# Keys' sums formed from the normalised rows, the value weights applied once, and sixteen table blocks ahead of the keys

**Profile.** One profiled execution on the slowest core, in us unless ns is written; L12 is line 12 of the kernel. 1 busy time (PEld: TensorE's weight loads), 2 busy tenths in 40 slices (PEclk: granted clock), 3 DMA queues, 4 the chain that ended last, 5 costly groups with the idle time before them and its releaser, 6 DMA issues.

```text
span 2191.1 us, 29836 instructions
## 1 busy us (share of the span) xinstructions
PE 1226.6 (56%) x6606; PEld 935.7 (43%) x6607; DVE 1014.0 (46%) x3546; ACT 356.4 (16%) x1165; POOL 800.2 (37%) x851
## 2 busy tenths in 40 slices
PE   2488769956565446364554464644464455444663
PEld 2377648844443335243343343433343334333442
DVE  6888999602443334333343333433333334333347
ACT  2735425411100001010100100100010010000110
POOL 0000014333553534534544444453543533535410
PEclk9599879977777778777786777877787777777885
DMA  7002002112221222222222222222222222222203
GB/s 166 1 2 76 1 17 60 53 57 63 80 79 55 81 62 74 78 59 71 78 64 69 75 64 67 77 77 62 77 67 62 79 63 64 77 61 78 64 22 117
DMA packets 81194, 142.34 MB, mean 65 GB/s; under 512 B 30709, under 2 KB 53483, under 8 KB 80519
## 3 DMA queue, kind: packets, MB, share of 16 engines
q0 software_dynamic: 37536, 102.55, 16.2%
q1 hardware_dynamic: 28554, 24.55, 4.2%
q10 hardware_dynamic: 15054, 14.65, 2.3%
HBM read 126.43 MB, written 12.80 MB: 64 GB/s over the span
## 4 chain that ended last, share of the span: by engine, by line
another core or an unknown queue 37%; PE 22%; issue 19%; DVE 10%; ACT 4%; SPq 4%; DMA 2%; ACTq 1%; DVEq 0%
PE bank L807 8%; PE bank L759 3%; SPq L336 2%; PE bank L688 2%; PE bank L696 2%; PE bank L699 2%; DMA bg_t<-in_L_mix_bg 2%; ACT keyB L552 2%; DVE big_t L899 1%; PE bank L782 1%; DVE keyA L971 1%; DVE keyB L971 1%; DVE keyB L970 1%; PE bank L706 1%
## 5 line engine op out<-in xcount | busy, mean ns | idle before, releaser
L402 POOL DMA_INDIRECT gath<-table,idx_stage x782 | 747.3, 956 | 924.7 <-SPq L338 632.2
L807 PE MATMUL bank<-w_sb,keyB 128*125 128x256 f32 x800 | 288.0, 536 | 583.8 <-ACT keyB L552 583.8
L1146 DVE TENSOR_SCALAR onehot<-iota_b,row_of,minus_row 128x128 bf16 x880 | 250.8, 318 | 603.2 <-issue 448.2
L807 PEld LDWEIGHTS bank<-w_sb,keyB 128*125 128x125 f32 x800 | 217.4, 279 | 658.8 <-ACT keyB L552 608.6
L759 PE MATMUL bank<-gath,onehot 128*128 x880 | 249.7, 396 | 124.5 <-SPq L335 78.8
L552 ACT ACTIVATE keyB<-bank,b_sb 128x125 f32<-128x125 f32 x400 | 108.3, 380 | 801.6 <-remote 763.5
L797 PE MATMUL bank<-vv,w_sb 128*128 128x125 f32 x1600 | 208.3, 287 | 48.1 <-issue 47.0
L797 PEld LDWEIGHTS bank<-vv,w_sb 128*128 128x128 f32 x1600 | 197.6, 203 | 38.9 <-issue 35.7
L759 PEld LDWEIGHTS bank<-gath,onehot 128*128 x880 | 85.3, 97 | 282.5 <-issue 205.1
L386 POOL TENSOR_TENSOR parts<-h_s,parts 125x256 f16<-125x256 f32 x50 | 48.0, 966 | 321.1 <-ACT parts L509 320.7
L1176 DVE SCALAR_TENSOR_TENSOR WT<-bank,norm,WT 125x256 f32<-125x256 f32 x50 | 24.2, 484 | 294.0 <-ACT WT L560 173.7
(11 more groups left out here) (263 smaller groups left out, 1595.4 us busy)
## 6 DMA issues: line engine op xcount, KB each, us to landing
gath<-table,idx_stage POOLq DMA_INDIRECT x782
parts<-table ACTq DMA_DIRECT2D x50, 125.0 KB
h_s<-in_x ACTq DMA_DIRECT2D x50, 125.0 KB
big_g<-in_x SPq DMA_DIRECT2D x5, 1120.0 KB
table<-parts SPq DMA_DIRECT2D x50, 112.0 KB
out<-big_g SPq DMA_DIRECT2D x10, 560.0 KB
w_sb<-in_L_ffn_w SPq DMA_DIRECT2D x2, 1024.0 KB
big_t<-w_sb SPq DMA_DIRECT2D x2, 1000.0 KB, 6.1
```

The lines of the kernel that those rows point to most:

```text
L402: g.indirect_dma_start(out=gath[:, j, :], out_offset=None, in_=table[:, :], in_offset=bass.IndirectOffsetOnAxis(ap=idx_stage[:, j:j + 1], ...
L807: last = t.matmul(bank[7][0:P, 0:C], hid[:, k, :], w2_sb[:, k, :], start=k == 0, stop=k == HC - 1)
L1146: last = nc.vector.tensor_scalar(onehot_g[:, slots, u * 128:(u + 1) * 128].rearrange("p a r -> p (a r)"), iota_b[:, :], row_of[:, bass.ds( ...
```

**Starting point.**

- median of 3 runs: 2193.26 us (2180.86 to 2194.26)
- the profiled execution: 2192.86 us, span 2191.1 us
- busy: TensorE, VectorE, ScalarE, GpSimd: 1226.6, 1014.0, 356.4, 800.2 us
- first table block's matmuls begin: 291.65 us
- keys' row ready, first key matmul: 311.10 us, TensorE idle 11.42 us before it
- 330 to 410 us: TensorE busy in all 80 us, granted clock 1.00
- 450 to 460 us: TensorE, ScalarE and VectorE busy 0.00 us, GpSimd 8 gathers
- ScalarE in 430 to 475, waits put down to "remote": 34.4 us in 3 waits
- one gather, time on GpSimd: 956 ns, with 0.30 us between two
- GpSimd's idle time before gathers, what ended it: 924.7 us, 632.2 of it SyncE's release of a ring block
- ScalarE, 125x256 fp32 from SBUF to SBUF (L459): 597 ns

**Task.**

```python
xn = layernorm(x)
# graph part
h = norm * (xn @ W.T + bias)
agg = segment_sum(h[cols], rows) + h
# linear attention: softmax of the keys over all rows, per column
q, k, v = split(xn @ Wqkv)                      # 8 heads of 32 columns
k = softmax(k, axis=rows)
context = einsum('nhd,nhv->hdv', k, v)
out = einsum('nhd,hdv->nhv', q, context)
mix = out * gate(xn) @ Wproj + bproj
# feed-forward
x1 = x + norm * agg + mix
y = gelu(layernorm(x1) @ w1 + b1) @ w2 + b2     # kept for the selected rows
```

**Modification.** The values are not formed. ScalarE makes the normalised rows again from x, which SyncE loads from DRAM window by window into two buffers, and TensorE sums exp(keys) transposed times the normalised rows (128 by 256 per half, and the column of ones). After the last window, the sums are copied, transposed and multiplied once with the value weights. The loops' order changes too: sixteen table blocks run before the first key window, in two groups of eight, and the sorted keys are transposed in key window 35. The release of the ring's last blocks waits for the product with the value weights. SyncE issues the table stores and the x loads in one program order, ahead of the wait for the indices.

```diff
@@ -58,7 +58,8 @@
 KMAX_AT = PEEK * (NPAIR - 1 - PEEK_FROM) + 8
 HELD = 16
 HIST_AT = (6, 14)
-KEYS_AT = 27
+KEYS_AT = 35
+MAINS_FIRST = (8, 16)
 LEADS = (4, 9, 16)
 XCH = 10
 NXL = NW // XCH
@@ -190,8 +191,11 @@
         rows_h = sb("rows_h", [65, C], BF16)
         row_part = Wg1_in[0:1, :, :].rearrange("p a c -> p (a c)").bitcast(BF16)
         ek = xn
-        vv_all = sb("vv", [128, 2, 2, 129])
-        vv = vv_all[0:P, :, :, :]
+        vv_all = sb("vv", [128, 2, C + 2])
+        x_n = vv_all[0:P, :, :]
+        x_raw = W_in[0:P, :, :]
+        key_sums = Wqc
+        key_sums_t = W_in
         rden = sb("rden", [128, 2])
         ctxn = lnb_wide
         xt = h_s
@@ -205,7 +209,7 @@
         x1 = keyA[0:P, 1 * C:2 * C]
         z = keyA[0:P, 2 * C:3 * C]
         zw = keyA[0:P, 3 * C:4 * C]
-        zT = vv_all[:, :, :, :].rearrange("p a b n -> p (a b n)")[:, 0:2 * P].rearrange("p (c n) -> p c n", c=2)
+        zT = vv_all[:, :, :].rearrange("p a n -> p (a n)")[:, 0:2 * P].rearrange("p (c n) -> p c n", c=2)
         hid = keyB[:, 0:HC * P].rearrange("p (k n) -> p k n", k=HC)
         mv2 = sb("mv2", [P, 2])
         rs2 = sb("rs2", [P, 3])
@@ -227,10 +231,11 @@
 
         s = {n: sem("s_" + n) for n in names}
         s_slot = [sem(f"s_slot{j}") for j in range(NB)]
+        s_xr = [sem(f"s_xr{j}") for j in range(2)]
         s_hself = [sem(f"s_hself{j}") for j in range(2)]
         s_xt = [sem(f"s_xt{j}") for j in range(2)]
         s_tab = [sem(f"s_tab{j}") for j in range(NPARTS)]
@@ -314,11 +319,27 @@
             sp.wait_ge(s["due"], 1)
             sp.wait_ge(s["gate"], NW)
             sp.dma_start(due_row[0:1, :].rearrange("a (i k) -> a i k", k=ROUND), visits_due[0:NROUND, :]).then_inc(s["duerow"], 16)
-            for m in range(NW):
+            def table_rows(m):
                 n = m % NPARTS
                 sp.wait_ge(s["split"], m + 1)
                 for lo, hi in row_parts:
                     sp.dma_start(tab_v[lo:hi, m, :], parts[lo:hi, n, :, :].rearrange("p a c -> p (a c)")).then_inc(s_tab[n], 16)
+
+            def x_rows(m):
+                if m >= 2:
+                    sp.wait_ge(s["xnr"], m - 1)
+                sp.dma_start(x_raw[:, m % 2, :], x_v[:, m, :]).then_inc(s_xr[m % 2], 16)
+
+            x_rows(0)
+            x_rows(1)
+            for n in range(MAINS_FIRST[1]):
+                table_rows(n)
+            for m in range(NW):
+                for n in range(MAINS_FIRST[1] + 2 * m, MAINS_FIRST[1] + 2 * m + 2):
+                    if n < NW:
+                        table_rows(n)
+                if m + 2 < NW:
+                    x_rows(m + 2)
 
             sp.wait_ge(s["tabs"], 2)
             sp.sem_inc(s["freed"], ROUND - LAG)
@@ -359,7 +380,7 @@
             g.memset(ident[:, :], 0.0).then_inc(s["const"], 1)
             g.memset(ones[:, :], 1.0).then_inc(s["const"], 1)
             g.memset(zeros[:, :], 0.0).then_inc(s["const"], 1)
-            g.memset(vv_all[:, :, :, 128:129], 1.0).then_inc(s["const"], 1)
+            g.memset(vv_all[:, :, C:C + 1], 1.0).then_inc(s["const"], 1)
             g.wait_ge(s["const"], 6)
             g.affine_select(out=ident[:, :], in_=ident[:, :], compare_op=ALU.not_equal, fill=1.0, base=0,
                             pattern=[[-1, 128]], channel_multiplier=1).then_inc(s["const2"], 1)
@@ -394,7 +415,7 @@
                     g.wait_ge(s_idx[part], i * 16 + 16)
                     for k in range(lo, hi):
                         if k == ROUND - 6 // GROUP:
-                            g.wait_ge(s["ctxd"], 1)
+                            g.wait_ge(s["vdone"], 1)
 
                         g.wait_ge(s["freed"], i * ROUND + (k + 1))
                         g.sem_inc(s["issued"], 1)
@@ -511,25 +532,33 @@
 
             def exponents(m):
                 j = m % 2
-                a.wait_ge(s["kv"], m + 1)
+                a.wait_ge(s_xr[j], m // 2 * 16 + 16)
                 if m >= 2:
                     a.wait_ge(s["ctxp"], m - 1)
+                a.activation(x_n[:, j, 0:C], x_raw[:, j, :], ACT.Identity, bias=nmr[:, m:m + 1],
+                             scale=rstd[:, m:m + 1]).then_inc(s["xnr"], 1)
+                a.wait_ge(s["kv"], m + 1)
                 a.activation(ek[:, j, :], bank[4 + j][0:P, 0:C], ACT.Exp).then_inc(s["ekv"], 1)
-                a.activation(vv[:, j, :, 0:128], bank[4 + j][0:P, C:2 * C].rearrange("p (h n) -> p h n", h=2),
-                             ACT.Copy).then_inc(s["ekv"], 1)
 
             a.wait_ge(s["normd"], 1)
-            h_out(0)
+            for n in range(0, MAINS_FIRST[0]):
+                h_out(n)
             a.wait_ge(s["kmt"], 1)
             a.activation(row_f[:, :], bank[3][0:1, C:2 * C], ACT.Copy, scale=-1.0).then_inc(s["kmx"], 1)
             a.activation(table_of[:, :], zeros[0:P, 0:1], ACT.Exp)
-            h_out(1)
+            for n in range(*MAINS_FIRST):
+                h_out(n)
             for m in range(NW):
                 exponents(m)
-                for n in (2 * m + 2, 2 * m + 3):
+                for n in range(MAINS_FIRST[1] + 2 * m, MAINS_FIRST[1] + 2 * m + 2):
                     if n < NW:
                         h_out(n)
 
+            a.wait_ge(s["ctxp"], NW)
+            for half in range(2):
+                a.activation(key_sums[:, half, :], bank[6 + half][:, 0:C], ACT.Copy).then_inc(s["sumcp"], 1)
+            a.wait_ge(s["sumtp"], 1)
+            a.activation(key_sums_t[:, :, :], bank[4][:, :].rearrange("p (c n) -> p c n", c=2), ACT.Copy).then_inc(s["sumtc"], 1)
             for n in range(NPARTS):
                 a.wait_ge(s_tab[n], tab_landed(NW, n))
 
@@ -688,37 +717,35 @@
                     t.matmul(bank[j][0:P, 0:C], xnT[:, m, c, :], WT[:, c, :], start=c == 0, stop=False)
                 t.matmul(bank[j][0:P, 0:C], ones_b[:, 0:P], rows_h[:, :], start=False, stop=True).then_inc(s["main"], 1)
 
-            def keys_values(m):
+            def keys_of(m):
                 j = m % 2
                 if m >= 2:
-                    t.wait_ge(s["ekv"], 2 * (m - 1))
+                    t.wait_ge(s["ekv"], m - 1)
                 for c in range(2):
                     t.matmul(bank[4 + j][0:P, 0:C], xnT[:, m, c, :], qkv[:, c, C:2 * C], start=c == 0, stop=False)
-                t.matmul(bank[4 + j][0:P, 0:C], ones_b[:, 0:P], rows_b[:, :], start=False, stop=True)
-                for c in range(2):
-                    last = t.matmul(bank[4 + j][0:P, C:2 * C], xnT[:, m, c, :], qkv[:, c, 2 * C:3 * C], start=c == 0, stop=c == 1)
-                last.then_inc(s["kv"], 1)
+                t.matmul(bank[4 + j][0:P, 0:C], ones_b[:, 0:P], rows_b[:, :], start=False, stop=True).then_inc(s["kv"], 1)
 
             def contexts(m):
                 j = m % 2
-                t.wait_ge(s["ekv"], 2 * m + 2)
+                t.wait_ge(s["xnr"], m + 1)
+                t.wait_ge(s["ekv"], m + 1)
                 for half in range(2):
-                    last = t.matmul(bank[6 + half][:, 0:129], ek[:, j, half * 128:(half + 1) * 128], vv[:, j, half, :],
-                                    start=False, stop=False, skip_group_check=True)
+                    last = t.matmul(bank[6 + half][:, 0:C + 1], ek[:, j, half * 128:(half + 1) * 128], x_n[:, j, 0:C + 1],
+                                    start=m == 0, stop=m == NW - 1, skip_group_check=True)
                 last.then_inc(s["ctxp"], 1)
 
             t.wait_ge(s["xstore"], NW)
             t.wait_ge(s["moved"], 32)
             t.wait_ge(s["rowsh"], 1)
-            main(0)
-            main(1)
+            for n in range(0, MAINS_FIRST[0]):
+                main(n)
             t.wait_ge(s["kmaxd"], NPAIR + 1)
             for half in range(2):
                 last = t.transpose(bank[3][0:1, C + half * 128:C + (half + 1) * 128], kmax[:, half:half + 1], ident[:, :])
             last.then_inc(s["kmt"], 1)
             t.wait_ge(s["gate"], NW)
-            for half in range(2):
-                t.matmul(bank[6 + half][:, 0:129], ident[:, :], zeros[:, 0:129], start=True, stop=False, skip_group_check=True)
+            for n in range(*MAINS_FIRST):
+                main(n)
             t.wait_ge(s["kmr"], 1)
             for m in range(NW):
                 if m == KEYS_AT:
@@ -727,16 +754,26 @@
                         last = t.transpose(bank[2 + b // 4][:, (b % 4) * 128:(b % 4 + 1) * 128],
                                            sorted_keys[:, b * 128:(b + 1) * 128], ident[:, :])
                     last.then_inc(s["keyp"], 1)
-                keys_values(m)
+                keys_of(m)
                 if m:
                     contexts(m - 1)
-                for n in (2 * m + 2, 2 * m + 3):
+                for n in range(MAINS_FIRST[1] + 2 * m, MAINS_FIRST[1] + 2 * m + 2):
                     if n < NW:
                         main(n)
             contexts(NW - 1)
+            t.wait_ge(s["sumcp"], 2)
+            for c in range(2):
+                for half in range(2):
```

(19 more changed lines are left out.)

**Estimate beforehand.** TensorE was taken to set the time in the key windows. The context ending near 451 instead of 508 us and Wqc some 55 us sooner, less a few us given back, gave 2142 us, range 2118 to 2172.

**Effect.** Change in run time: -0.95%.

The changed kernel took 2167.81 us (median of 17 runs), the kernel before, in runs beside it, 2189.51 us. The ratio is 0.9905, with a 95% interval of 0.988 to 0.9929: about 21 us, where the forecast of 2142 us meant some 50. The time lies inside the stated range; the gain was missed. One of the 17 runs, 2394.33 us at a lower granted clock, is a slow one and does not enter the ratio. The profiled execution has a span of 2159.5 us, against 2191.1 before.

The account below looks back on a forecast made before the run.

Parts of the forecast that it names:

- the term for the first window: Main loop's first window: its 16 gathers at 1.25 us run to about 467, Wqc at about 475, some 55 us sooner.
- the larger part: Key windows: gathers start only near 445, so ScalarE's standstill beside them, 34.4 us in all, mostly goes.
- the end of the context: After the last key window: windows end near 447, the tail of transposes and value products near 451, against 508 before.
- the sixteen blocks ahead: Before the first key window: 16 blocks at 1.7 us each from 292, bringing that window to about 321, against 311.
- the arithmetic: TensorE's passes in key windows: each window falls by about 0.45 us, to 3.8 with blocks and 1.85 without.
- The way to the other side: Key windows: late x rows make each nearly 5 us, gathers start at 560, about 2240 us; slower by over 1%, 0.07.
- The loop behind: Main loop: waits more for TensorE's chain than for gathers, keeps its pace; a few us given back.

**Why the prediction was right in kind and wrong in size.**

**The main cause.** The change ends the attention's context (VectorE's reciprocals of the denominators) 56.7 us sooner, at 452.1 instead of 508.8 us, but the first window of the main loop gives 30 us of it back. From there to Wqc, the attention's folded weights, which need the first window's sums out of the way on TensorE, it takes 51 us instead of 21. It does so because the gathers now flow back to back, one per 1.25 us, just while SyncE has to report each block's arrival to TensorE, and in such a flow SyncE's instructions, of 0.02 to 0.26 us in the median, take about 0.70 us each. From the fourth on, blocks reach TensorE 8 to 10 us apart, although their data moves at the gathers' pace (107 GB/s). What is left, 26 us at Wqc, is of the size of the measured gain, about 21 us or 0.95%.

**The step that failed** is the term for the first window: its 16 gathers, at 1.25 us each, were to run to about 467 and Wqc was to come at about 475. The gathers kept to it; Wqc came at 503.3. The prediction had seen that ScalarE stood still for 34.4 us while gathers flowed, took it for a loss that ends when the key windows are out of the way, and asked of no other engine whether it would stand in the same flow: SyncE's reports of arrivals were put at nothing. The runs showed that the loss only changes its owner. In the kernel before with its gathers held until the keys were nearly done, the context ended 34 us sooner, the first window took 56 us, and the time was unchanged (ratio 1.0011, 0.999 to 1.0032). In the changed kernel with the gathers let go early again, by having ScalarE issue the x loads, the context ended 31 us later, the first window took 21 us, and Wqc stood within 1 us. So the end of the standstill, which the prediction called the larger part, was worth nothing by itself, and nearly the whole forecast error of 26 us is this one term: 28 us at Wqc.

**That it is the flow** and not new code or late data: with two small memsets after each gather, so that one came every 2.1 us, SyncE's instructions in the same code were back at 18 to 268 ns in the median and the first window's last block was taken at 486 instead of 497 us, with slower gathers. With the gathers stopped after nine blocks until the first window was summed, SyncE recovered within 5 us of the last one and Wqc came at 481.9; the second burst then fell on the second window, and the total was the changed kernel's (0.9901 against 0.9905). In the changed kernel the sixteenth gather's rows had landed at 468, and the 0.70 us came back in SyncE's third round through the same loop. The Trainium skill ("Runtime: NRT & Kernel Launch", section "Instruction fetch mechanics") says that a taken branch out of the fetched window forces a fetch and stalls; by that rule alone the first pass would have stayed slow in the paced kernel too, and it did not.

**How the flow reaches SyncE and ScalarE** no run here shows. Two ways stay open. One is an instruction fetch that the gathers hold up. The other is the recording itself: each of the 782 gathers counts its semaphore up by 16 landing events, and of these 12,512 the trace of the changed kernel kept 1915, that of the paced kernel 10,266. So in the flow events are lost, and whether their recording holds the engines up, or both only suffer from the same traffic, is not separated. Every time here is of an execution whose span and clock were recorded; none shows the flow without any recording.

**Right: the end of the context.** Forecast about 451, measured 452.1, but by terms that cancel. Key windows began at 313 and not 321, because the sixteen blocks ahead began at 289.6 and not 292 and took 1.37 us each (to 311.5) and not 1.7. The 17 windows with two blocks took 3.8 us each, as forecast. The 33 without took 2.07 us on average against 1.85, some 7 us in all, because x rows, only two buffers deep, came late: ScalarE waited 61.9 us for them, and TensorE 6.8 us for ScalarE's rows made from them.

**Right in sign, too large: the arithmetic.** Fewer passes were to save 0.45 us in each of 50 windows, 22 us, less about 4 us for the tail of transposes and products. With the arithmetic alone, two blocks ahead as before, the gain was 0.3% (ratio 0.9969, 0.9948 to 0.9989), some 7 us. The undisturbed window did fall as forecast, to 3.80 and 1.85 us. But windows that wait for x rows take back 7 us: against the kernel before with its gathers held, all 50 are 14 us shorter, the tail is 3.4 us longer, and the context ends 10 us sooner. The sixteen blocks ahead were worth about 4 us by the prediction's terms (seven windows fewer with blocks, 14 us, for a start 10 us later); they brought 5 us at the end of the context (459.85 against 464.82) and 10 us between the medians (ratio 0.9896 beside the same runs).

**Right: the rivals.** The way to the other side was that x rows, queued behind the table stores in SyncE's order, hold a key window at 5 us; the slowest single window took 4.33 us. The loop behind kept its pace, as forecast: the lead won at Wqc, 26.3 us, was 25.6 at the third window. Its reason was not quite the one given: the longest wait of TensorE in that loop is not its own chain but ScalarE's standstill in the gather flow, 591.4 us before the feed-forward's second product in the changed kernel and 583.8 in the kernel before; with gathers one in 2.1 us it is 0.0, and waits for arrivals, 749.0 us, stand in its place.

**What to carry to other kernels.**

A stall that is seen on one engine beside a flow of transfers may belong to the flow: before counting its end as a gain, ask which engine stands in the same flow after the change, and look at the durations of the idle-looking engine's sequencer instructions, not only at its waits. Where one engine only relays semaphores between gathers and their reader, it is a stage of the pipeline with a time of its own, to be put in the sum. And a prefetch lead that looks like a luxury can be what hides that stage.

**What was not expected of the hardware.**

- While GpSimd issued gathers of 128 rows of 1 KB without a pause (one in 1.25 us), SyncE's register, load and semaphore instructions took 0.70 us each. In the changed kernel's first burst, from 446.9 us, the first such row begins at 457.5 and the last 6.8 us behind the last gather; in later bursts some begin within 1 to 5 us. VectorE's register instructions are stretched too (244 of 1682 over 0.4 us), TensorE's are not (0 of 1660). ScalarE stood still for 6 to 17 us between instructions in the key windows, and up to 21.6 us in the main loop. At one gather in 2.1 us one such row of SyncE is left, of 875, and none of VectorE.
- TensorE's matmuls in the same stretch were not slowed: a block's two took 1.03 us at 472 to 497 us, with gathers flowing, and 1.03 us in the paced kernel.
- Slower gathers finished the first window sooner: 35 us from the first gather to the last block at 2.1 us each, 50 us at 1.25 us each.
- The trace loses events in the flow: it kept 1915 of the gathers' 12,512 landing events, against 10,266 with paced gathers.
